# Some thirty entries of the four engines' order tables moved in a fused attention and expert kernel

**Trace summary.** The page is one execution under the profiler, slowest core; times in us unless marked ns, Lnnn a source line. Parts: engine busy times, 40 slices in busy tenths (PEclk is TensorE's granted clock), DMA queues, the critical chain, the costliest instruction groups (busy, mean ns, idle before and its releaser), DMA issues.

```text
span 154.4 us, 2929 instructions; the slowest of 8 cores (152.1 to 154.4 us)
## 1 busy us (share of the span) xinstructions
PE 136.2 (88%) x939; PEld 127.6 (83%) x939; DVE 108.5 (70%) x453; ACT 80.0 (52%) x158; POOL 44.6 (29%) x77
## 2 busy tenths in 40 slices
PE   0157839699999999999999999999999999999990
PEld 0046728599999999899879889998899999999990
DVE  0464989993998999996998676799384675243262
ACT  3006446237598746794473574839827332636500
POOL 5220954762222772032635303021232010000000
PEclk9999999999999999999999999999999999999999
DMA  3585991000000010000100000001000000110001
GB/s 82 134 251 141 278 279 31 0 0 4 0 4 4 2 34 0 0 4 0 51 2 4 0 0 0 0 4 54 18 0 0 4 0 0 39 33 0 0 0 51
DMA packets 9294, 5.83 MB, mean 38 GB/s; under 512 B 944, under 2 KB 8768, under 8 KB 9280
## 3 DMA queue, kind: packets, MB, share of 16 engines
q1 hardware_dynamic: 8992, 5.46, 12.6%
q10 hardware_dynamic: 288, 0.20, 0.8%
HBM read 4.60 MB, written 1.05 MB: 37 GB/s over the span
## 4 chain that ended last, share of the span: by engine, by line
PE 60%; DVE 16%; issue 8%; DMA 5%; SPq 5%; POOL 3%; ACT 1%; DVEq 0%; POOLq 0%; ACTq 0%
PE y_bank L736 31%; PE hid_bank L765 8%; PE hid_bank L766 8%; PE hid_bank L771 8%; DMA b_rows<-L_ffn_b_dram 5%; DVE acc L521 2%; PE bank_a L849 2%; DVE score L600 2%; SPq L287 1%; DVE x_norm L527 1%; PE bank_a L775 1%; DVE y_norm L527 1%; SPq L286 1%; DVE st_h L507 1%; POOL xn_lo L406 1%
## 5 line engine op out<-in xcount | busy, mean ns | idle before, releaser
L434 ACT ACTIVATE hid<-hid_bank,b_sb 128x384 f32<-128x384 f32 (+2 forms) x80 | 45.8, 604 | 32.8 <-PE hid_bank L771 32.5
L736 PE MATMUL y_bank<-W_sb,hid 128*128 128x128 f32 x512 | 62.1, 276 | 0.2 <-DVE acc L521 0.2
L736 PEld LDWEIGHTS y_bank<-W_sb,hid 128*128 128x128 f32 x512 | 60.2, 192 | 1.0 <-issue 0.5
L521 DVE SCALAR_TENSOR_TENSOR acc<-y_bank,gate,acc 128x128 f32<-128x128 f32 x128 | 36.6, 344 | 20.1 <-PE y_bank L736 19.8
L765 PE MATMUL hid_bank<-xn_hi,W_lo 128*128 128x384 f32 (+2 forms) x80 | 31.0, 388 | 0.0
L766 PE MATMUL hid_bank<-xn_hi,W_hi 128*128 128x384 f32 (+2 forms) x80 | 28.8, 360 | 0.0
L771 PE MATMUL hid_bank<-xn_lo,W_hi 128*128 128x384 f32 (+2 forms) x80 | 27.8, 358 | 0.0
L771 PEld LDWEIGHTS hid_bank<-xn_lo,W_hi 128*128 128x128 f32 x80 | 15.7, 198 | 1.5
L766 PEld LDWEIGHTS hid_bank<-xn_hi,W_hi 128*128 128x128 f32 x80 | 16.0, 200 | 1.0
L765 PEld LDWEIGHTS hid_bank<-xn_hi,W_lo 128*128 128x128 f32 x80 | 15.9, 199 | 1.0
L406 POOL TENSOR_TENSOR xn_lo<-xn,xn_hi 128x384 fp32r<-128x384 f32 (+2 forms) x5 | 5.3, 1053 | 16.9 <-ACT xn L493 16.9
(11 more groups left out here) (106 smaller groups left out, 177.0 us busy)
## 6 DMA issues: line engine op xcount, KB each, us to landing
W_sb<-L_ffn_W_dram SPq DMA_DIRECT2D x1, 1024.0 KB, 11.6
x_in<-x_dram SPq DMA_DIRECT2D x2, 256.0 KB, 7.2
adj_in<-adj_dram SPq DMA_DIRECT2D x2, 256.0 KB, 5.5
out_dram<-acc SPq DMA_DIRECT2D x2, 256.0 KB, 2.3
x_in<-x_dram SPq DMA_DIRECT2D x2, 192.0 KB, 5.9
adj_in<-adj_dram SPq DMA_DIRECT2D x2, 192.0 KB, 6.1
out_dram<-acc SPq DMA_DIRECT2D x2, 192.0 KB, 2.1
x_in<-x_dram SPq DMA_DIRECT2D x1, 128.0 KB, 3.4
```

Source lines behind the costliest of these rows:

```text
L434: a.activation(hid[e % NH][:, h, 0:tokens], hid_bank[m % NHB][:, 0:tokens], ACT.Gelu, bias=b1_sb[:, m:m + 1]).then_inc(act[m], 1)
L521: ins = v.scalar_tensor_tensor(acc[q][:, j, :], y_bank[e % NYB][:, j * D:(j + 1) * D], gate[q][:, j, e:e + 1], acc[q][:, j, :], ALU.mult, ...
L736: ins = t.matmul(y_bank[e % NYB][:, j * D:(j + 1) * D], hid[e % NH][:, h, cols], W2_sb[:, e * HH + h, :], start=(h == 0), stop=(h == HH - 1))
```

**Timings so far.**

| what | before |
|---|---|
| device time, median of 3 runs (lowest to highest) | 157.53 us (157.21 to 157.95) |
| span of the profiled execution, slowest core (all cores) | 154.4 us (152.1 to 154.4) |
| TensorE matmul busy | 136.2 us, 88% |
| VectorE busy | 108.5 us, 70% |
| ScalarE busy | 80.0 us, 52% |
| GpSimd busy | 44.6 us, 29% |
| TensorE busy from 35 to 60 us | 25.0 of 25.0 us |
| TensorE busy from 120 to 150 us | 30.0 of 30.0 us |
| first expert product starts | 31.82 us |
| idle of TensorE before the first expert product's logits | 0.33 us |

**Task.**

```python
def _L0_gnn_ref(h, adj, W, a, gamma, beta):
    Wh = jnp.matmul(h, W)
    s1 = jnp.einsum('bnf,f->bn', Wh, a1)
    s2 = jnp.einsum('bnf,f->bn', Wh, a2)
    e = s1[:, :, None] + s2[:, None, :]
    e = jnp.where(e > 0, e, ALPHA * e)
    e = jnp.where(adj > 0, e, NEG)
    attention = jax.nn.softmax(e, axis=2)
    h_prime = jnp.matmul(attention, Wh)
    ...
    return jax.nn.gelu(hn, approximate=False)

def _L0_ffn_ref(x, gamma, beta, Wr, br, W1, b1, W2, b2):
    ...
    logits = jnp.einsum('bsd,de->bse', xn, Wr) + br
    top_vals, top_idx = jax.lax.top_k(logits, K)
    w = jax.nn.softmax(top_vals, axis=-1)
    ...
    for e in range(E):
        h = jax.nn.gelu(jnp.einsum('bsd,dh->bsh', xn, W1[e]) + b1[e], approximate=False)
        y_e = jnp.einsum('bsh,hd->bsd', h, W2[e]) + b2[e]
        y = y + y_e * w_full[..., e, None]
    return y
x = x + _L0_gnn_ref(_layernorm(x, axis=-1), adj, ...)
x = x + _L0_ffn_ref(_layernorm(x, axis=-1), ...)
```

**Modification.** The order tables get new contents: about thirty words stand a few places earlier or later. No word is added or taken away, and the operations, buffers and waits behind each word stay as they are. In the diff the lines are broken anew, so it shows more lines than words that moved.

```diff
@@ -44,42 +44,44 @@
 PROGRAM = {
     "PE": """
         node_scores.0 scores.0 node_scores.1 warm.0 probT.0 scores.1 mix.0 project.0 probT.1 mix.1 turn_rows.0
-        warm.0 warm.0 project.1 ffn_norm.0 warm.0 warm.0 logits.0 up.0.0 up.0.1 up.0.2 scores.2 up.0.3 down.0.0
-        gatesT.0 up.0.4 bias_term.0 down.0.1 up.0.5 down.0.2 up.0.6 ffn_norm.1 down.0.3 up.0.7 logits.1 down.0.4
-        up.1.0 down.0.5 probT.2 down.0.6 down.0.7 mix.2 up.1.1 project.2 up.1.2 up.1.3 gatesT.1 down.1.0 bias_term.1
-        down.1.1 scores.3 up.1.4 up.1.5 down.1.2 up.1.6 up.1.7 down.1.3 down.1.4 down.1.5 probT.3 down.1.6
-        ffn_norm.2 down.1.7 mix.3 logits.2 up.2.0 project.3 up.2.1 up.2.2 gatesT.2 down.2.0 down.2.1 bias_term.2
-        up.2.3 up.2.4 down.2.2 up.2.5 up.2.6 ffn_norm.3 down.2.3 down.2.4 scores.4 up.2.7 logits.3 down.2.5 down.2.6
-        probT.4 up.3.0 mix.4 down.2.7 gatesT.3 project.4 up.3.1 up.3.2 up.3.3 bias_term.3 down.3.0 down.3.1 up.3.4
-        up.3.5 ffn_norm.4 down.3.2 logits.4 down.3.3 up.3.6 down.3.4 up.3.7 down.3.5 down.3.6 up.4.0 down.3.7
-        gatesT.4 up.4.1 up.4.2 up.4.3 bias_term.4 down.4.0 down.4.1 down.4.2 up.4.4 up.4.5 up.4.6 down.4.3 up.4.7
-        down.4.4 down.4.5 down.4.6 down.4.7
+        warm.0 project.1 ffn_norm.0 warm.0 warm.0 warm.0 logits.0 up.0.0 up.0.1 up.0.2 scores.2 up.0.3
+        down.0.0 gatesT.0 up.0.4 bias_term.0 down.0.1 up.0.5 down.0.2 up.0.6 ffn_norm.1 down.0.3 up.0.7
+        logits.1 down.0.4 up.1.0 down.0.5 probT.2 down.0.6 down.0.7 mix.2 up.1.1 project.2 up.1.2 up.1.3
+        gatesT.1 down.1.0 bias_term.1 down.1.1 up.1.4 scores.3 up.1.5 down.1.2 up.1.6 up.1.7 down.1.3 down.1.4
+        probT.3 down.1.5 down.1.6 ffn_norm.2 mix.3 down.1.7 logits.2 up.2.0 project.3 up.2.1 up.2.2 gatesT.2
+        down.2.0 down.2.1 bias_term.2 up.2.3 up.2.4 up.2.5 up.2.6 down.2.2 ffn_norm.3 down.2.3 down.2.4
+        scores.4 up.2.7 logits.3 down.2.5 down.2.6 probT.4 up.3.0 mix.4 down.2.7 gatesT.3 project.4 up.3.1
+        up.3.2 down.3.0 up.3.3 bias_term.3 down.3.1 up.3.4 up.3.5 ffn_norm.4 down.3.2 logits.4 down.3.3 up.3.6
+        up.3.7 down.3.4 down.3.5 down.3.6 up.4.0 down.3.7 gatesT.4 up.4.1 up.4.2 up.4.3 bias_term.4 down.4.0
+        down.4.1 down.4.2 down.4.3 up.4.4 up.4.5 down.4.4 up.4.6 down.4.5 up.4.7 down.4.6 down.4.7
     """,
     "ACT": """
-        node_scores.0 softmax.0 node_scores.1 split_W1_hi.0 split_W1_hi.1 split_W1_hi.2 split_W1_hi.3 probT.0 mix.0
-        softmax.1 probT.1 affine.0 turn_rows.0 mix.1 ffn_norm.0 up.0.0 up.0.1 up.0.2 affine.1 up.0.3 gatesT.0 up.0.4
-        up.0.5 up.0.6 ffn_norm.1 up.0.7 softmax.2 probT.2 up.1.0 mix.2 up.1.1 up.1.2 gatesT.1 up.1.3 up.1.4 affine.2
-        up.1.5 up.1.6 softmax.3 up.1.7 probT.3 ffn_norm.2 mix.3 up.2.0 up.2.1 up.2.2 gatesT.2 affine.3 up.2.3 up.2.4
-        up.2.5 ffn_norm.3 up.2.6 up.2.7 softmax.4 probT.4 mix.4 up.3.0 up.3.1 gatesT.3 up.3.2 up.3.3 affine.4 up.3.4
-        ffn_norm.4 up.3.5 up.3.6 up.3.7 up.4.0 gatesT.4 up.4.1 up.4.2 up.4.3 up.4.4 up.4.5 up.4.6 up.4.7
+        node_scores.0 softmax.0 node_scores.1 split_W1_hi.0 split_W1_hi.1 split_W1_hi.2 probT.0 split_W1_hi.3
+        mix.0 softmax.1 probT.1 affine.0 turn_rows.0 mix.1 ffn_norm.0 up.0.0 up.0.1 up.0.2 affine.1 up.0.3
+        gatesT.0 up.0.4 up.0.5 up.0.6 ffn_norm.1 up.0.7 softmax.2 probT.2 up.1.0 mix.2 up.1.1 up.1.2 gatesT.1
+        up.1.3 up.1.4 affine.2 up.1.5 up.1.6 softmax.3 up.1.7 probT.3 ffn_norm.2 mix.3 up.2.0 up.2.1 gatesT.2
+        up.2.2 affine.3 up.2.3 up.2.4 up.2.5 up.2.6 ffn_norm.3 up.2.7 softmax.4 probT.4 mix.4 up.3.0 up.3.1
+        up.3.2 gatesT.3 affine.4 up.3.3 up.3.4 ffn_norm.4 up.3.5 up.3.6 up.3.7 up.4.0 gatesT.4 up.4.1 up.4.2
+        up.4.3 up.4.4 up.4.5 up.4.6 up.4.7
     """,
     "DVE": """
-        norm_stats.0 normalise.0 W_a.0 norm_stats.1 mask.0 scores.0 normalise.1 mask.1 probT.0 split_W1_lo.0
-        split_b2.0 scores.1 project.0 affine.0 norm_stats.2 probT.1 mask.2 ffn_stats.0 normalise.2 ffn_norm.0
-        project.1 node_scores.2 logits.0 affine.1 gates.0 ffn_stats.1 bias_term.0 down.0.0 down.0.1 ffn_norm.1
-        scores.2 down.0.2 norm_stats.3 down.0.3 norm_stats.4 down.0.4 down.0.5 logits.1 probT.2 gates.1 down.0.6
-        normalise.3 down.0.7 project.2 node_scores.3 bias_term.1 mask.3 affine.2 down.1.0 scores.3 down.1.1 down.1.2
-        ffn_stats.2 down.1.3 down.1.4 ffn_norm.2 down.1.5 down.1.6 down.1.7 normalise.4 logits.2 gates.2 probT.3
-        project.3 affine.3 bias_term.2 down.2.0 down.2.1 ffn_stats.3 ffn_norm.3 node_scores.4 down.2.2 down.2.3
-        mask.4 scores.4 down.2.4 down.2.5 logits.3 gates.3 down.2.6 down.2.7 probT.4 project.4 affine.4 ffn_stats.4
-        bias_term.3 down.3.0 ffn_norm.4 down.3.1 down.3.2 down.3.3 logits.4 gates.4 down.3.4 down.3.5 down.3.6
-        down.3.7 bias_term.4 down.4.0 down.4.1 down.4.2 down.4.3 down.4.4 down.4.5 down.4.6 down.4.7
+        norm_stats.0 normalise.0 W_a.0 mask.0 mask.1 norm_stats.1 scores.0 normalise.1 split_b2.0 probT.0
+        scores.1 split_W1_lo.0 project.0 affine.0 norm_stats.2 mask.2 probT.1 ffn_stats.0 normalise.2
+        ffn_norm.0 project.1 node_scores.2 logits.0 affine.1 gates.0 ffn_stats.1 bias_term.0 down.0.0 down.0.1
+        ffn_norm.1 scores.2 down.0.2 norm_stats.3 down.0.3 down.0.4 norm_stats.4 down.0.5 probT.2 logits.1
+        down.0.6 gates.1 normalise.3 down.0.7 project.2 node_scores.3 bias_term.1 mask.3 affine.2 down.1.0
+        down.1.1 scores.3 down.1.2 ffn_stats.2 down.1.3 down.1.4 ffn_norm.2 down.1.5 down.1.6 down.1.7
+        normalise.4 logits.2 probT.3 gates.2 project.3 affine.3 bias_term.2 down.2.0 ffn_stats.3 down.2.1
+        mask.4 ffn_norm.3 node_scores.4 down.2.2 down.2.3 down.2.4 scores.4 logits.3 down.2.5 gates.3 down.2.6
+        down.2.7 probT.4 project.4 affine.4 ffn_stats.4 ffn_norm.4 bias_term.3 down.3.0 down.3.1 down.3.2
+        logits.4 down.3.3 gates.4 down.3.4 down.3.5 down.3.6 down.3.7 bias_term.4 down.4.0 down.4.1 down.4.2
+        down.4.3 down.4.4 down.4.5 down.4.6 down.4.7
     """,
     "POOL": """
-        norm_stats.0 norm_stats.1 split_W1_lo.1 split_W1_lo.2 split_W1_lo.3 project.0 split_b2.0 norm_stats.2
-        ffn_stats.0 normalise.2 ffn_norm.0 project.1 logits.0 affine.1 ffn_stats.1 ffn_norm.1 logits.1 norm_stats.3
-        norm_stats.4 normalise.3 project.2 affine.2 ffn_stats.2 ffn_norm.2 logits.2 normalise.4 project.3 affine.3
-        ffn_stats.3 ffn_norm.3 logits.3 project.4 affine.4 ffn_stats.4 ffn_norm.4 logits.4
+        norm_stats.0 norm_stats.1 split_W1_lo.1 split_W1_lo.2 split_W1_lo.3 project.0 norm_stats.2 ffn_stats.0
+        normalise.2 ffn_norm.0 project.1 logits.0 split_b2.0 affine.1 ffn_stats.1 ffn_norm.1 logits.1
+        norm_stats.3 norm_stats.4 normalise.3 project.2 affine.2 ffn_stats.2 ffn_norm.2 logits.2 normalise.4
+        project.3 affine.3 ffn_stats.3 ffn_norm.3 logits.3 project.4 affine.4 ffn_stats.4 ffn_norm.4 logits.4
     """,
 }
 
```

**Estimate beforehand.** TensorE was taken to bound about 119 us from the first expert product, leaving its start and clock to decide; +0.85 us at the start, -0.2 us later, softened by the clock, gave about +0.4 us: 157.9 us, range 156.6 to 159.0 us.

**Effect.** The edit cost 1.8% of the run time.

The changed kernel took 160.31 us (median of 19 runs, 158.9 to 162.45), the kernel before 158.44 us (19 runs, 156.39 to 160.69) in the same comparison. The ratio is 1.018, with a 95% interval of 1.0141 to 1.0218: slower.

The account below looks back on a forecast made before the run.

Parts of the forecast that it names:

- the stretch behind the first product is bound by TensorE and can't shrink: From 31.8 to 151 us TensorE is busy nearly without a break; these about 119 us can only gain small stalls.
- The 0.2 us wait that was to come back: TensorE's only wait on another engine's arithmetic after the start-up, 0.2 us long; the change could give it back.
- GpSimd's b2 product leaves the affine's stretch without effect, as the table load covers it: Start-up: GpSimd's b2 product leaves the stretch of the affine, but the table load covered that; no gain counted.
- the W1 low half on VectorE, 0.69 us, and a softmax sum, 0.16 us, add 0.85 us to the path: VectorE's start-up: both move onto the path to the first expert product, which starts 0.85 us later.
- the clock keeps the time of its rise, which would halve the delay: At about 36.2 us: earlier work runs at half rate, so a start 0.85 us later loses only half of that.
- The prediction's counter-case: Third warm matmul closes the 0.33 us gap before the first logits; clock rises some 2 us sooner; 156.7 us; faster: 0.22.
- The sum: +0.85 us at the start, -0.2 us later, softened by the clock: about +0.4 us in the likeliest case.

**Why the prediction was wrong.**

The prediction forecast 157.9 us, no change that counts (+0.4 us). The kernel became 1.8% slower, 160.31 us against 158.44 us. The main cause is GpSimd's b2 product, moved out of the attention part of block 0. VectorE's feed-forward norm of block 0 (y_norm) and GpSimd's product x_Wa for block 2 now start within 0.05 us of each other, so y_norm, on the path to the first expert product, takes 2.62 us instead of 1.55 us on every core. With GpSimd's table of the changed kernel alone, the kernel before took a ratio of 1.0107 (1.0022 to 1.0193).

The stretches named below are means over the eight cores of one profiled execution, counted from ScalarE's first cast of W1 to TensorE's end; this whole took 135.84 us before and 137.81 us after.

- *That the stretch behind the first product is bound by TensorE and can't shrink:* right. From block 1's first product to the end it took 105.31 us before and 105.39 us after, though most of the moved words stand there. The 0.2 us wait that was to come back went, and one of 0.7 us for the gates of block 2 came.
- *That GpSimd's b2 product leaves the affine's stretch without effect, as the table load covers it:* this step failed. For the GELU of block 0 it was true. But the affine (0.61 instead of 1.38 us) also stands ahead of VectorE's attention norm of block 2, which then ended just before GpSimd's root for y_norm instead of just after it, and the two engines collided. Cost: 0.82 us between the first projection's statistics and the feed-forward norm's transposes (8.75 to 9.57 us). The prediction followed one chain behind the shortened operation and left the other unfollowed.
- *That the W1 low half on VectorE, 0.69 us, and a softmax sum, 0.16 us, add 0.85 us to the path:* mis-sized. The statistics of the first projection came 0.14 us later relative to the cast of W1 (5.90 to 6.04 us). The prediction took the b2 rows to be what VectorE had waited for; on seven of the changed kernel's cores they had landed before W1. The cast and subtraction of b2 then ran at 12.5 to 14.2 us in 0.23 and 0.28 us, instead of 1.3 and 1.26 us beside GpSimd's W1 subtractions, and that paid for the W1 part. It doesn't always pay: over 32 cores of four profiled kernels with the new order the stretch averaged 6.26 us, against 5.97 us over 32 with the old. On 13 of those cores VectorE's score of block 1 started 0.03 to 0.05 us behind GpSimd's third W1 subtraction and took 1.63 to 1.67 us, where it takes 0.56 us ahead of it; on five, up to 7.69 us, the b2 rows landed late. Undoing VectorE's start alone lowered the ratio to 1.0081 (1.0038 to 1.0125).
- *That the clock keeps the time of its rise, which would halve the delay:* wrong in sign. On average the rise came 4.45 us behind the first product instead of 3.52 us, and the stretches it touches cost instead of giving back: 0.35 us ahead of the first product and 0.58 us from there to block 1. The prediction had read the clock on core 3, the only core whose granted clock is shown as 1.00 throughout; on the other cores' rows it moves between the levels several times. There the rise was at about 35.8 us and not at 36.2 us. Two changes bear on it: an idle time ahead of the first norm, longer by 1.1 us with the collision, and one warm matmul less ahead of it. With the first alone the rise came 4.11 us behind the product, with the second alone 4.47 us; with such a scatter among cores (2.8 to 6.0 us in these two) neither mean stands by itself. What is clear is the stretch of upper clock ahead of the norm: 19 of 32 cores have it with two warm matmuls ahead of block 1's projection, 3 of 32 with one. The prediction's counter-case, a third warm matmul behind the norm that brings the clock up sooner, didn't occur: with the warm matmuls alone moved the ratio was 1.004 (0.998 to 1.0099). The Trainium skill, "TensorE: Matmul & The Clock Gate", Part 1, says that the clock follows how busy the engine has been of late; the rows with and without the moved matmul agree.
- *The sum:* +0.85 us, half of it given back by the clock, and -0.2 us make about +0.2 us and not +0.4 us. This slip is small beside the terms that failed.

With GpSimd's word and the warm matmuls both put back, the ratio fell from 1.018 to 1.006 (1.0013 to 1.0107), which is about two thirds of the loss; in the stretches counted above it is 1.04 of 1.97 us. Not settled is the rest: these stretches explain 1.97 us, the ratio stands for about 2.8 us (1.8% of 158.4 us), and the two medians lie 1.87 us apart. In the profiled executions W1 also landed 0.5 us later after than before (14.54 against 14.04 us, means), which varied as much among kernels with the same loads (14.0 to 15.7 us), and the slowest core loses more than the mean: from the cast of W1 to TensorE's end the longest of the eight cores took 139.8 us after and 136.5 us before. Neither was separated. What makes the 0.7 us wait for the gates wasn't isolated either. It came with every form of the changed kernel that was looked at, also with GpSimd's table put back, and not with GpSimd's table alone or the warm matmuls alone in the kernel before, so other moved words make it, and it costs no more than the 0.08 us of the last stretch.

**What to carry to other kernels.**

When an operation of an engine that shares a path into memory with another is taken away, don't only ask whether the end of the operation that it had slowed was critical: follow each thing that now becomes ready sooner, and look for a pair of operations on the two engines whose starts lie within a few tenths of a microsecond. Here 0.16 us of relative start (0.21 to 0.05 us) cost VectorE's y_norm 1.07 us. Cut every core's time at fixed events and count from the landing of the loads: one core's page, or the total, would have hidden the collision of y_norm and x_Wa, the unsteady start of VectorE and the lost stretch of upper clock.

**What the hardware showed unexpectedly.**

- Whether a VectorE operation is held by a GpSimd one depends on which starts first by very little, and the margin isn't the same for every pair. The two tiles of y_norm (the feed-forward norm of block 0) took 1.55 us with 0.21 us of lead over GpSimd's x_Wa and 2.62 us with 0.05 us. The score of block 1 took 0.56 us where it led GpSimd's W1 subtraction by 0.03 to 0.10 us, and 1.63 to 1.67 us where it was 0.03 to 0.05 us behind. The affine of block 0 beside GpSimd's b2 product took 1.38 us instead of 0.61 us.
- The clock's upper level isn't kept through the start-up: on core 2 of the kernel before it was 1.00 from 28 to 30 us, 0.50 from 32 to 34 us, though TensorE was busy for the whole of the latter stretch, and 1.00 again from 36 us. The clock fell after the idle time ahead of the first norm (27.7 to 28.7 us), not in it.
- One load's landing spreads widely among cores of one execution: the b2 cast of the changed kernel started at 12.5 to 14.2 us on seven cores and at 18.9 us on the eighth, where VectorE was idle 6.15 us for it.
